# Where the transposed thresholds and denominators are put: the idle accumulator instead of the columns of the values

### What is the reference?

```python
q = (x @ Wq).reshape(b, n, HEADS, DIM) * DIM ** (-0.5)            # HEADS 8, DIM 64
kv_scores, indices = _pk(x, Wq_pk, pk_keys)       # sims with 2 x 64 half keys, top 16 of each,
                                                  # top 16 of their 256 sums, softmax over the 16
ind = indices + offsets[None, None, :, None]      # 4096 rows of each table per head
k = jnp.einsum('bnhk,bnhkd->bnhd', kv_scores, keys_table[ind])
v = jnp.einsum('bnhk,bnhkd->bnhd', kv_scores, values_table[ind])
sim = jnp.einsum('bihd,bjhd->bhij', q, k)         # causal mask, softmax
out = jnp.einsum('bhij,bjhd->bhid', attn, v)
return out @ Wo
```

### What was edited?

`token_rows(n)` writes its 16x128 result into the first columns of `acc[n % 2]`, the accumulator that the running unit does not use, and not into columns 512 to 639 of `side`, where the values lie. It no longer waits for ScalarE's copy of the values (`v_ready`); it waits that the accumulator was read (`acc_scaled`) and that the last rows were copied. The first product of a unit, which overwrites the accumulator, waits for the copy of the rows (`rows_ready`), and the transposition of the probabilities, which overwrites `side`, does not wait for it any more. The order of work on each engine stays.

```diff
                     if v >= 4:
                         pe.wait_ge(q["y_ready"], v - 3)
-                    elif v == 3:
-                        pe.wait_ge(q["rows_ready"], 2)
-                    elif v == 2:
-                        pe.wait_ge(q["rows_ready"], 1)
-                    elif v == 1:
-                        pe.wait_ge(q["sT_ready"], 1)
+                    elif v > 0:
+                        pe.wait_ge(q["sT_ready"], v)
...
                     if n > 0:
                         pe.wait_ge(q["rden_ready"], n)
                     if n >= 2:
-                        pe.wait_ge(q["v_ready"], n - 1)
-                    elif n == 1:
-                        pe.wait_ge(q["sT_ready"], 3)
-                    else:
-                        pe.wait_ge(q["sT_ready"], 2)
-                    nc.tensor.transpose(side[0:2 * TILES, HALF:HALF + P], pack[:].rearrange("p a t -> p (a t)"), ident[:]
+                        pe.wait_ge(q["acc_scaled"], n - 1)
+                    if n > 0:
+                        pe.wait_ge(q["rows_ready"], n)
+                    nc.tensor.transpose(acc[n % 2][0:2 * TILES, 0:P], pack[:].rearrange("p a t -> p (a t)"), ident[:]
                                         ).then_inc(q["rows_ps"], 1)
...
                     pe.wait_ge(q["v_ready"], w + 1)
-                    pe.wait_ge(q["rows_ready"], min(w + 3, UNITS + 1))
                     for t in range(TILES):
...
+                    if c == 0:
+                        pe.wait_ge(q["rows_ready"], u + 1)
                     if c == 0 and u >= 2:
                         pe.wait_ge(q["acc_scaled"], u - 1)
...
-                    a.copy(tok_rows[:], side[0:2 * TILES, HALF:HALF + P]).then_inc(q["rows_ready"], 1)
+                    a.copy(tok_rows[:], acc[n % 2][0:2 * TILES, 0:P]).then_inc(q["rows_ready"], 1)
```

### What did one profiled run look like?

One profiled execution on the slowest core, in us unless ns is written; L12 is line 12 of the kernel. 1 busy time (PEld: TensorE's weight loads), 2 busy tenths in 40 slices (PEclk: granted clock), 3 DMA queues, 4 the chain that ended last, 5 costly groups with the idle time before them and its releaser, 6 DMA issues. The chain is left out here.

```text
span 4712.0 us, 62397 instructions
## 1 busy us (share of the span) xinstructions
PE 4469.3 (95%) x20999; PEld 2215.6 (47%) x20999; DVE 4249.6 (90%) x12247; ACT 4117.3 (87%) x2831; POOL 286.6 (6%) x313
## 2 busy tenths in 40 slices
PE   8499999999999999999999999999999999978798
PEld 7344444444444444444444444444444444447454
DVE  7699999999999999999999999999999999857577
ACT  4299999999999999999999999999999999966011
POOL 0000000000000000000000000000000000000011
PEclk8599999999999999999999999999999999988899
DMA  8366667677766676667766766666776766610564
GB/s 216 86 161 157 157 161 166 155 163 170 177 151 155 157 174 153 155 153 183 166 156 158 168 159 157 156 163 163 165 166 158 173 157 156 153 46 1 195 240 173
DMA packets 230069, 739.69 MB, mean 157 GB/s; under 512 B 25537, under 2 KB 59666, under 8 KB 220402
## 3 DMA queue, kind: packets, MB, share of 16 engines
q1 hardware_dynamic: 205170, 649.17, 53.3%
q0 software_dynamic: 24320, 86.00, 11.1%
q10 hardware_dynamic: 256, 0.52, 0.1%
HBM read 698.89 MB, written 70.26 MB: 163 GB/s over the span
## 5 line engine op out<-in xcount | busy, mean ns | idle before, releaser
L944 PE MATMUL acc<-weight,table 128*128 128x512 f32 x7680 | 3394.2, 596 | 22.4 <-ACT weight L1029 22.4
L1073 DVE TENSOR_TENSOR weight<-tile_a,tile_b 128x2048 f32<-128x2048 f32 x960 | 2213.8, 2306 | 146.9 <-DMA tile_a<-sT_all 69.1
L944 PEld LDWEIGHTS acc<-weight,table 128*128 128x128 f32 x7680 | 1434.9, 190 | 1704.4 <-issue 1652.6
L1022 ACT ACTIVATE weight<-weight 128x2048 f32<-128x2048 f32 x960 | 1824.1, 1900 | 75.3 <-DVE weight L1073 72.5
L1029 ACT ACTIVATE weight<-weight 128x2048 f32<-128x2048 f32 x960 | 1821.7, 1898 | 0.0
L944 PE MATMUL acc<-moved,table 128*128 128x512 f32 x512 | 230.2, 592 | 0.0
L1875 DVE SCALAR_TENSOR_TENSOR gated<-ps_h,nb,gateB 128x1024 f32<-128x1024 f32 x128 | 158.5, 1279 | 76.5 <-PE ps_h L1727 65.9
L1086 DVE MATCH_REPLACE8 rest<-listed,sims 128x64 f32<-128x64 f32 x1024 | 207.7, 215 | 0.0
L1090 DVE MATCH_REPLACE8 rest<-listed,rest 128x64 f32<-128x64 f32 x1024 | 202.5, 209 | 0.0
L810 POOL DMA_DIRECT2D moved<-sT_all x128 | 107.6, 984 | 1070.3 <-DMA moved<-sT_all 1068.8
L1084 DVE MAX8 listed<-sims 128x8 f32<-128x64 f32 x1024 | 159.0, 218 | 9.2 <-PE sims L855 6.8
(11 more groups left out here) (229 smaller groups left out, 3429.7 us busy)
## 6 DMA issues: line engine op xcount, KB each, us to landing
tile_a<-sT_all SPq DMA_DIRECT2D x512, 512.0 KB, 8.5
tile_b<-sT_all SPq DMA_DIRECT2D x256, 512.0 KB, 8.8
moved<-sT_all SPq DMA_DIRECT2D x128, 512.0 KB, 7.8
moved<-sT_all POOLq DMA_DIRECT2D x128, 512.0 KB, 8.5
gateB<-gates_dram SPq DMA_DIRECT2D x64, 1024.0 KB, 5.9
sT_all<-sT SPq DMA_DIRECT2D x64, 512.0 KB, 6.0
rdenB<-rows_all SPq DMA_DIRECT2D x64, 512.0 KB, 13.4
table_sorted<-in_table SPq DMA_DIRECT2D x16, 1024.0 KB, 13.7
```

The source lines that it names most:

```text
L944: last = mm(acc[u % 2][:, cc], table[:, jp, i, low, :], buffer(u, d)[:, low, cc], start=c == 0, stop=c == CHUNKS - 1)
L1022: a.activation(buffer(u, d)[:], buffer(u, d)[:], ACT.Prelu, alpha=STEEP).then_inc(q["bent"], 1)
L1073: v_.tensor_tensor(weight[n % RING][:], spread(tile_a[i % A_RING][:], 1, 2), tile_b[:, 2 * jp:2 * jp + 2], ALU.add).then_inc(q["sum_dve"], 1)
```

### What were the times without the change?

| | |
|---|---|
| time, median of 3 runs | 4694.03 us (4688.71 to 4697.84) |
| the profiled execution | 4713.86 us, span 4712.0 us |
| busy over the whole span | PE 95%, DVE 90%, ACT 87%, POOL 6% |
| PE, 240 to 4050 us (memory stage) | 3757.95 of 3810.00 us, granted clock 1.00 |
| ACT, same stretch | 3752.68 us |
| DVE, same stretch | 3630.55 us |
| DMA share, same stretch | 0.69 |

### What was predicted before the run?

The prediction took VectorE to pace the memory stage, with TensorE a follower. It took 2.6 us at the end and some 1.4 us gained before, together 4 us, from 4694 us to reach 4690 us, range 4676 to 4702.

### Did it help?

New time over old: 0.9977, so close to no change.

| | before | after |
|---|---|---|
| median | 4697.84 us (21 runs) | 4687.58 us (21 runs) |
| profiled execution | 4713.86 us | 4680.19 us |
| ratio of the times | | 0.9977, 95% interval 0.9969 to 0.9984 |

The change makes the kernel 0.23% faster, 10.8 us (7.5 to 14.6). The two profiled executions lie 33.7 us apart, three times as much as the medians, so a difference of the profiles is not yet one of the kernels. The tiles landed faster in the execution after (median 8.1 us, before 8.7, in the memory stage), and so did `table_sorted` in the stage ahead of it, where the change has no part (11.9 us, before 13.7).

A forecast was written before the change was run, and what follows sets the result against it.

The forecast's parts named there:

- 4690 us, from 4 us gained.: Whole kernel: 2.6 us and some 1.4 us saved, together 4 us off 4694; called no change, chance 0.75.
- A small gain at the end of the stage, 4 us.: Last two units, which have no similarities: TensorE finishes 9.7 us behind ScalarE, room for 6 us; 4 us expected.
- 2.6 us of waiting in the last unit but one: First of the last two units: 2.6 us of TensorE's old wait for the copied values falls away.
- 1.4 us gained before: Ahead of the last two units: some 1.4 us gained, added to the 2.6 us.
- The wait for the values moves to the similarities.: Middle units: TensorE, 0.8 us earlier, stops instead at the similarities, which wait for the queries; slack there 0.6 us.
- ScalarE and VectorE see nothing.: Middle of the memory stage: TensorE's wait only moves, so the other two engines are unaffected; only the end differs.
- VectorE sets the pace.: Memory stage: VectorE paces; it lost 123.9 us before its sums, and ScalarE's 55.2 us idle mostly ended with those sums.
- TensorE is a follower, for VectorE waited for it only 2.9 us.: Memory stage: TensorE hands back buffers early enough; only 2.9 us of VectorE's loss before its sums was TensorE.
- the ring of weights: Buffers that TensorE hands back in the memory stage, early enough by the forecast; VectorE lost 2.9 us to TensorE.
- The whole 52 us could be on the path, near 4643 us.: Rival: TensorE's idle time at the pack transposition is truly on the path, near 4643 us; small chance, faster overall 0.17.
- The new position bunches transfers and VectorE loses 0.3 us more a unit.: Rival: delayed similarities or bunched transfers cost VectorE 0.3 us in each of 64 units, 4713 us; slower overall 0.08.
- the new wait ahead of a unit's first product: Start of a unit: it asks for a ScalarE copy done before that product's weights, so it costs nothing.

### Why was the prediction right in its range and wrong in where the gain comes from?

The main cause of the gain is a loop through two engines, once in each unit (one of the 64 equal rounds of the memory stage, some 62 us each, in 32 chunks). ScalarE's copy of the values released TensorE's transposition; TensorE then worked 40.8 us, up to the raw scores of the next unit, which release ScalarE's copy of the scores. ScalarE's own work between its two copies is 40.4 to 40.5 us at the least. So whenever VectorE had not already made ScalarE late, ScalarE waited: 8.5 us in all, 20 times, in the profile with the old wait put back into the changed kernel. The change cuts the transposition's wait for the values. The way from the copy of the values to the raw scores falls to 38.6 us, the copy of the scores starts 1.8 us or more after their end in all middle units, and ScalarE's wait for them is 0. A part of it seems to go through TensorE's clock, which was not tried by itself: the granted clock fell 8 times inside the stage in the five profiles with the old wait in the middle, each time right behind such a wait, and the 7 of these falls that lie inside a loop went with a loop 1.7 us longer (1.63 of the 8.5 us of ScalarE's waiting are one of them); the three profiles without the wait had none. The rest of the gain is the end of the stage, where TensorE now finishes 6.05 us behind ScalarE and not 9.67 (8.7 in the profile with the old wait put back).

- **"4690 us, from 4 us gained."** The gain was 10.8 us and not 4. That the time came out only 2.4 us from the forecast is partly luck: the kernel before took 4697.84 us in the median of 21 runs and 4694.03 us in that of the 3 runs that the forecast started from.
- **"A small gain at the end of the stage, 4 us."** About the right size: the backlog fell by 2.6 to 3.6 us, and with the old wait left out in the last three units alone the ratio was 0.9994 (0.9982 to 1.0006), 2.8 us, which does not exclude 0. But the terms of the sum, 2.6 us of waiting in the last unit but one and 1.4 us gained before, are not borne out; that they came near is luck. In three other kernels with the old wait at the end (put back into the changed kernel; the raw scores earlier; the raw scores later) TensorE waited 1.25, 2.29 and 0.57 us at that place, and the backlog at the end was 8.7 us in all three. So the length of the wait does not set the backlog: the wait seems to hold TensorE at one distance behind ScalarE's copy of the values, however long it is. In all four kernels in which TensorE did not wait there, the backlog was 6.05 us. The last 1.0 us of the 9.67 went with a fall of TensorE's clock in the one profile that the forecast read.
- **"The wait for the values moves to the similarities."** Half right: in the profile after, TensorE waits 27.4 us there, where 51.8 us had stood at the transposition. But that the wait moves inside TensorE does not say that nobody outside sees it. Between the old place of the wait (chunk 11) and the new one (chunk 5 of the next unit) lie the raw scores (chunk 1), and they now come 2.2 us earlier against ScalarE's copy of the values (38.6 and not 40.8 us behind it).
- **"ScalarE and VectorE see nothing."** This step failed. It took one place where TensorE waits for ScalarE and one where it would next, and did not ask which of TensorE's results in between ScalarE waits for. ScalarE did see it: 8.5 us of waiting for the raw scores with the old wait put back, none without. That is the part of the 10.8 us that the forecast of 4 us lacks. With the old wait kept and the raw scores moved 1.7 us ahead, together with the queries, for which ScalarE never waited, the kernel gained 5.6 us (0.9 to 10.3); with both moved 1.7 us back it lost 1.46% (1.29 to 1.64), with 99.6 us of ScalarE idle time before the copy.
- **"VectorE sets the pace."** Not by itself. In the 3810 us of the memory stage that were looked at, ScalarE was busy for 3752.68 us and VectorE for 3630.55, so ScalarE had less idle time to give, and the 99.6 us for which it waited for raw scores moved back went with 65 us more for the kernel.
- **"TensorE is a follower, for VectorE waited for it only 2.9 us."** True of the ring of weights, but it is one of several ways back from TensorE. The way back through the raw scores was in the waits of the kernel before as well, with 1.9 us in 4 times, and looked harmless. The likely reason that it was small is that in that execution VectorE kept ScalarE waiting 52.5 us (32.7 us in the profile with the old wait put back), at the second pair of chunks ahead of the copy of the scores, and two latenesses at nearly the same place do not add: where VectorE had made ScalarE late, the raw scores were there in time. The slack was to be read off the timeline of the kernel before, below: values copied at 1983.99, raw scores ended at 2024.76, that is 40.8 us, and the copy of the scores began at 2026.25, so all the slack was 1.5 us, in a unit in which ScalarE had itself waited 1.61 us for VectorE.

```profile
1983.43 0.56 ACT L1008 COPY values<-side 128x512 f32<-128x512 f32 x1
...
2018.88 1.91 ACT L1022 ACTIVATE weight<-weight 128x2048 f32<-128x2048 f32 x1 [1.61 <-DVE weight L1073]
...
2023.26 1.50 PE L843 MATMUL side<-hT,score_w 128*128 128x512 f32 x4
...
2026.25 0.99 ACT L985 COPY sT<-side 128x1024 f32<-128x1024 f32 x1
```

- **"The whole 52 us could be on the path, near 4643 us."** Rightly given a small chance: TensorE's idle time at the transposition is not by itself a loss to the kernel. 37.5 us of it still stood there in the kernel whose raw scores came earlier, and it was faster than before.
- **"The new position bunches transfers and VectorE loses 0.3 us more a unit."** This did not come: VectorE waited 96.1 us for tiles after the change and 120.5 before. Nor did the new wait ahead of a unit's first product cost anything that the profile shows, as predicted.

The place of the rows does not matter: with the new place and the old wait the ratio was 0.9999 (0.9988 to 1.0009), and with the old place and the transposition two chunks later 0.9970 (0.9961 to 0.9980). Nor does it help to bring TensorE nearer still: with the similarities two chunks later in the changed kernel the ratio was 0.9979 (0.9968 to 0.9990).

The Trainium skill, page "Perfetto Trace Analysis", section "Optimization Strategy", says to look at the gaps of the engine that is being optimised and to find the semaphore that each waits for. This case agrees in part: with the old wait put back, the gaps of ScalarE before the copy of the scores, 8.5 us, told more than the larger ones of TensorE at the transposition, 35.3 us; but in the profile of the kernel before the same row held only 1.9 us.

What stays open: 8.5 us of waits in one profile and 2.6 to 3.6 us at the end make 11 to 12 us, the timed gain is 10.8 (7.5 to 14.6), and the parts timed alone (5.6 and 2.8 us) have intervals as wide as themselves. The split between them is good to a few us only. Why the kernel with the transposition later in the old place came out at 0.9970, a little under the changed one, was not followed; the intervals overlap.

### What carries over to other kernels?

When two engines in fixed program order are both full, look for loops between them: a result of A lets B go on, and a later result of B lets A go on. Add up B's work between the two points and A's work between them; if they are within a per cent, as here 40.8 and 40.5 us, small waits of A for B's result are on the path, although both engines look 98 to 99% busy and the wait listed on A is tiny. Then it is enough to move one step in B's order by a little: the one that waits for A later, as the transposition two chunks later (ratio 0.9970), or the one that A waits for earlier, as the raw scores (0.9988). A step moved the wrong way by 1.7 us cost 65 us in 64 units.

### What did the runs show of the hardware?

TensorE's granted clock fell to its lower level (1.2 GHz, shown as 0.50) for 3.4 us at a time between long stretches at the full one (2.4 GHz, shown as 1.00). In the changed kernel with the old wait put back it did so once before the last product of the memory stage. First the transposition just ahead of it, from the timeline, then two windows of the same profile; columns: window and length, busy time of PE, PEld, DVE, ACT, POOL with counts, granted clock, DMA share, GB/s:

```profile
3214.71 0.27 PE L866 MATMUL acc<-ident,pack 128*16 128x128 f32 x1 [2.06 <-issue]
```

```profile
3214.90:3218.30 3.40, 3.40 (x6) 1.34 (x6) 3.33 (x15) 3.40 (x3) 0.00 (x0) 0.50 0.00 0
3220.00:3226.00 6.00, 6.00 (x16) 2.65 (x15) 5.97 (x15) 6.00 (x6) 0.80 (x1) 1.00 0.08 13
```

The loop of that unit took 42.5 us where it takes 40.82, and ScalarE paid for it:

```profile
3257.07 1.02 ACT L982 COPY sT<-side 128x1024 f32<-128x1024 f32 x1 [1.63 <-PE side L839]
```

The same happened twice in the kernel before, three times with the old wait kept in all units but the last three, and once each with the raw scores earlier and later. Each of these 8 falls began 0.1 to 1.2 us after the start of a transposition before which TensorE had stood still for 1.99 to 2.64 us. Not every such wait was followed by one: 16 others of 1.89 to 2.29 us in the same profiles were not. In the 7 cases in which the raw scores of a next unit followed, the loop took 1.7 us more; the eighth, in the kernel before, came in the last unit but one. The changed kernel, the one with the transposition later and the one with the similarities later, which have no such wait, had no fall in the middle of the stage. If the waits bring the falls about, one wait on a follower costs more than its own length, half the clock for 3.4 us as well. That was not tried by itself; it rests on these 8 of 8 and 0 in three profiles.

The Trainium skill, page "TensorE: Matmul & The Clock Gate", section "Terms", gives the penalty as the throttled time multiplied by one less the granted share; for 3.4 us at one half that is an estimate of 1.7 us. The trace agrees: 42.5 less 40.82 us is 1.7 us.
